# Attention 1's score products, one fill of two heads at a time or two fills of four heads

## The edit

`pe_scores1` does nothing for an odd fill. For an even fill `n` it waits until the bank pairs of `n` and `n + 1` are both free, and issues the eight matmuls of both fills: for each block of keys the four heads of the quad on four strips, one after the other, into the four banks. The semaphore is raised once per fill as before, after the last matmul of each. The odd fill's matmuls so stand one slot earlier in TensorE's order; the slots of all other work stay.

```diff
@@ -951,18 +951,25 @@
             return slice(PC * head, PC * (head + 1))
 
         def pe_scores1(eng, n):
-            h, quad, hp, kp = FILLS1[n]
-            b = pair_of["scores1", n]
+
+            if n % 2:
+                return
+            h, quad, _, kp = FILLS1[n]
+            both = [pair_of["scores1", n + hp] for hp in range(2)]
             wait_heads(eng, max(h, kp), 2, quad)
-            wait_bank(eng, 2 * b, 2 * b + 1)
+            for b in both:
+                wait_bank(eng, 2 * b, 2 * b + 1)
             for m in range(2):
                 kb = 2 * kp + m
-                for j in range(2):
-                    ins = eng.matmul(pair[b][:, j, cols(m)], mem1.k_st[strip(2 * hp + j), quad, kb * P:(kb + 1) * P], q_st[strip(2 * hp + j), quad, cols(h)],
-                                     start=(m == 0), stop=True, skip_group_check=True)
-            ins.then_inc(s1_ps, 1)
-            who = "act" if n in FILL_ON_ACT else "dve"
-            read_when(p1_ready[who], fills_taken(n + 1, who), 2 * b, 2 * b + 1)
+                for hp, b in enumerate(both):
+                    for j in range(2):
+                        ins = eng.matmul(pair[b][:, j, cols(m)], mem1.k_st[strip(2 * hp + j), quad, kb * P:(kb + 1) * P],
+                                         q_st[strip(2 * hp + j), quad, cols(h)], start=(m == 0), stop=True, skip_group_check=True)
+                    if m:
+                        ins.then_inc(s1_ps, 1)
+            for hp, b in enumerate(both):
+                who = "act" if n + hp in FILL_ON_ACT else "dve"
+                read_when(p1_ready[who], fills_taken(n + hp + 1, who), 2 * b, 2 * b + 1)
 
         def pe_pv1(eng, g):
             h, quad, _, kp = FILLS1[2 * g]
```

## The computation

```python
scores = jnp.einsum('bhqd,bhkd->bhqk', q, k) / jnp.sqrt(jnp.asarray(HD, q.dtype))
w = jax.nn.relu(scores)
return w / (jnp.sum(w, axis=-1, keepdims=True) + KERN_EPS)
...
out = jnp.einsum('bhqk,bhkd->bhqd', attn, v)
...
out = out @ w_out + b_out
y = x + out
...
return (y - mu) * jax.lax.rsqrt(var + LN_EPS) * gamma + beta
```

## Baseline

| | |
|---|---|
| time, median of 3 runs | 342.56 us (341.85 to 343.67) |
| time of the profiled execution | 340.76 us |
| span of its slowest core (core 3) | 339.0 us |
| PE busy | 297.5 us (88%) |
| VectorE busy | 235.2 us (69%) |
| ScalarE busy | 215.2 us (63%) |
| granted TensorE clock, mean of core 3 | 0.978 |
| score matmuls of attention 1 (L961) | 128, first start 243.4, last 277.9 us |
| PE in 243 to 283 us | 36.37 of 40.00 us busy, clock 1.00 |
| VectorE, ScalarE in 243 to 283 us | 24.81, 28.49 us busy |

### Its profile

The page is one execution under the profiler, slowest core; times in us unless marked ns, Lnnn a source line. Parts: engine busy times, 40 slices in busy tenths (PEclk is TensorE's granted clock), DMA queues, the critical chain, the costliest instruction groups (busy, mean ns, idle before and its releaser), DMA issues.

```text
span 339.0 us, 7331 instructions; the slowest of 8 cores (332.4 to 339.0 us)
## 1 busy us (share of the span) xinstructions
PE 297.5 (88%) x2388; PEld 252.5 (74%) x2388; DVE 235.2 (69%) x598; ACT 215.2 (63%) x416; POOL 101.3 (30%) x124
## 2 busy tenths in 40 slices
PE   2699999977999859698788999999989997999994
PEld 2578798966666638587677899999856555999994
DVE  2675487988877546377676778767755767897673
ACT  3674255646544634167646889777758794888882
POOL 4432022014221120044602262643430040735323
PEclk9999999999999996789999999999999999999999
DMA  6942305000000102738575130220000000200300
GB/s 134 291 134 52 76 19 106 3 0 3 2 0 2 46 4 66 148 90 214 139 174 135 55 119 1 65 65 0 2 0 2 2 3 31 97 2 26 117 3 15
DMA packets 18278, 20.72 MB, mean 61 GB/s; under 512 B 3650, under 2 KB 14274, under 8 KB 18242
## 3 DMA queue, kind: packets, MB, share of 16 engines
q1 hardware_dynamic: 18242, 20.25, 22.6%
HBM read 19.33 MB, written 0.92 MB: 60 GB/s over the span
## 4 chain that ended last, share of the span: by engine, by line
PE 59%; DVE 15%; issue 8%; DMA 7%; ACT 6%; POOL 4%; SPq 1%; POOLq 0%; ACTq 0%; DVEq 0%
PE pair L635 11%; PE pair L641 10%; PE pair L640 10%; PE pair L770 6%; DMA wb<-weights 4%; DVE rmax L1368 2%; PE pair L921 2%; PE pair L891 2%; PE bank L635 2%; PE bank L942 2%; PE bank L641 2%; PE bank L640 2%; PE bank L977 1%; DVE h_lo L1265 1%; PE pair L961 1%
## 5 line engine op out<-in xcount | busy, mean ns | idle before, releaser
L635 PE MATMUL pair<-xnT_hi,w_hi 128*128 128x256 f32 x226 | 77.1, 341 | 3.4 <-DVE w_lo L1154 3.1
L640 PE MATMUL pair<-xnT_lo,w_hi 128*128 128x256 f32 x218 | 62.9, 289 | 0.0
L641 PE MATMUL pair<-xnT_hi,w_lo 128*128 128x256 f32 x218 | 62.9, 289 | 0.0
L1265 DVE TENSOR_TENSOR h_lo<-hid,h_hi 128x512 fp32r<-128x512 f32 x56 | 43.6, 783 | 12.2 <-ACT h_hi L1088 11.7
L1084 ACT ACTIVATE hid<-pair,bias 128x256 f32<-128x256 f32 x104 | 47.3, 475 | 7.4 <-PE pair L641 5.7
L1080 ACT ACTIVATE gate<-pair,bias 128x256 f32<-128x256 f32 x64 | 29.2, 471 | 32.4 <-PE pair L641 24.9
L635 PEld LDWEIGHTS pair<-xnT_hi,w_hi 128*128 128x128 f32 x226 | 45.4, 201 | 5.7 <-issue 3.2
L770 PE MATMUL pair<-hid,w_down 128*128 128x256 f32 x128 | 40.0, 403 | 5.0 <-DVE hid L1259 4.7
L640 PEld LDWEIGHTS pair<-xnT_lo,w_hi 128*128 128x128 f32 x218 | 43.4, 199 | 1.2
L641 PEld LDWEIGHTS pair<-xnT_hi,w_lo 128*128 128x128 f32 x218 | 43.1, 198 | 0.0
L635 PE MATMUL pair<-h_hi,w_hi 128*128 128x256 f32 x128 | 37.8, 296 | 0.6 <-DVE h_lo L1265 0.3
(11 more groups left out here) (223 smaller groups left out, 675.9 us busy)
## 6 DMA issues: line engine op xcount, KB each, us to landing
wb<-weights SPq DMA_DIRECT2D x20, 256.0 KB, 5.0
stage<-in_w SPq DMA_DIRECT2D x16, 256.0 KB, 4.5
wb<-weights SPq DMA_DIRECT2D x8, 512.0 KB, 4.8
early<-in_w SPq DMA_DIRECT2D x8, 256.0 KB, 6.8
w_down<-in_w SPq DMA_DIRECT2D x4, 256.0 KB, 6.8
stage<-in_wa SPq DMA_DIRECT2D x4, 256.0 KB, 6.0
heads<-aT SPq DMA_DIRECT2D x2, 256.0 KB, 2.2
x<-in_x SPq DMA_DIRECT2D x2, 128.0 KB, 3.6
```

Of the source, the lines that this page charges most:

```text
L635: eng.matmul(o, w_hi_, v_hi, start=start, stop=False, **kw)
L640: eng.matmul(o, w_hi_, v_lo, start=False, stop=False, **kw)
L641: return eng.matmul(o, w_lo_, v_hi, start=False, stop=stop, **kw)
L1265: return eng.tensor_tensor(two(h_lo, m), hidden_pair(vt, p), two(h_hi, m).bitcast(F32), ALU.subtract)
```

## Forecast, written ahead of the run

The prediction took a chain passing from engine to engine, TensorE only one link, to bound the end. Delays of 0.4 to 0.6 us, with small returns from merged fills, summed to plus 0.5: 343.1 us, range 341.3 to 345.0.

## On the chip

Change in run time: +1.2%.

The changed kernel took 347.21 us (345.7 to 347.84, 4 runs) against 342.81 us in the runs beside it: a ratio of 1.0123, with a 95% interval of 1.0077 to 1.0169, or 4.4 us more. The profiled execution took 347.84 us; its slowest core had a span of 346.1 us.

The account below looks back on a forecast made before the run.

Parts of the forecast that it names:

- The step that two neighbouring fills already overlap: Score matmuls on TensorE: four take 0.42 us, eight in two adjacent fills only 0.45 us, so merging saves nothing there.
- The step that the fills standing apart would give back 3.4 us of TensorE time: Eight of sixteen pairs of fills stand apart; each gives back some 0.42 us, with little of it on the path.
- The step that the merged fill waits at the start for VectorE's read of a bank: Stage start: fill 0 waits until 244.31 instead of running at 243.42; 0.4 of 0.9 us returns, tail about 0.4 later.
- The step that the saved TensorE time becomes waiting in the middle: Fills 14 and 15 wait for the third of ScalarE's five relus; VectorE's eviction before the take-out comes perhaps 0.6 us later.
- The step that at the end the logits wait for VectorE: Stage end: the logits wait for a VectorE eviction (278.82) behind the same chain, so an earlier TensorE gains nothing.
- The way to a slower time that was named: Double fills leave one filled pair; an evicting engine idles 0.42 us on the path in five more pairs: 345.2 us; slower 0.22.

## Looking back

### Why the prediction was wrong

The main cause: TensorE works in program order, and the odd fills, pulled one slot ahead and tied to a double fill that waits for two of three bank pairs, now wait in front of products that are ready. TensorE's idle time in front of the score matmuls grew from 1.4 to 8.5 us. The stretch of attention 1, from the last-but-one combine of the FFN before to the transpose of the next router's weights, grew from 39.3 to 42.6 us by that alone, and to a mean of 43.9 us over the cores with the half clock that followed. These 4.6 us are close to the 4.4 us that the kernel lost. The forecast was 0.5 us more (343.1 us).

- The step that two neighbouring fills already overlap, so that four strips save nothing there, was right. Eight matmuls took 0.45 us before and 0.43 to 0.44 us after, and with the two fills' strips in series again the kernel stayed at 347.8 us with the same 42.6 us.
- The step that the fills standing apart would give back 3.4 us of TensorE time was right too: in the stretch TensorE was busy for 35.5 us before and for 32.2 us after at full clock. Its idle time grew by 6.5 us, twice as much.
- The step that the merged fill waits at the start for VectorE's read of a bank, and that the tail and the layer norm come about 0.4 us later, was right. The transpose behind the tail came 4.13 us after that read in place of 3.70.
- The step that the saved TensorE time becomes waiting in the middle, and the first half's take-out (VectorE's read of its value products) comes perhaps 0.6 us later, had the right mechanism and half the size. It came 1.26 us later (core 5: 23.79 in place of 22.53 us after the start of the stretch). Behind it came another 0.5 us, most of it because the copy of the turned output stood on ScalarE behind two relus and started 0.38 us after its input in place of 0.03; the layer norm's result for the next router was ready 1.8 us later (35.47 in place of 33.69 us), where the sum had 0.4 to 0.6.
- The step that at the end the logits wait for VectorE, so that an earlier TensorE gains nothing, is the one that failed. It took TensorE to be early there. It was late: the last double fill waited 1.31 us for a relu in front of a value product and of the layer norm's turn (its transpose on TensorE), which came 2.22 us after its input in place of 0.59. That is 1.6 us which the sum did not have; with the 1.8 us before it, it makes up the growth of the stretch at full clock. With four value products put in front of the waiting fills, the turn came 2.0 us earlier and the stretch fell to 41.2 us.
- The way to a slower time that was named was an evicting engine that idles 0.42 us in five more pairs, as each double fill leaves it only one filled pair, with 345.2 us. It came in part. At full clock ScalarE idled 9.7 us in front of its relus in place of 6.2. With both fills at the even slot and separate waits it idled 7.1 us and the stretch was 41.1 us. So the joint wait brought 2.5 us of this idling and 1.5 us of the stretch, and the order of the fills, which was not named, the other 1.8 us.
- The clock had no term. Six of eight cores ran part of the stretch at 1.2 GHz, which made their stretch 1.2 to 3.3 us longer; with extra products in TensorE's waits all eight cores stayed at 2.4 GHz and at 42.6 us.

In full clock, then: order 1.8, joint wait 1.5, and on the mean core 1.3 us of lost clock. The joint wait without the merged fills cost more: 355.3 us in all, and with its idle time filled a stretch of 45.1 us, 5.8 us more than before; moving and merging the odd fills gave back 2.5 of the 5.8. These parts are shown by the stretch and not by the totals, since the part ahead of the stretch varies by more and the slowest core counts: the kernels with stretches of 41.1 to 42.6 us at full clock took 346.2 to 347.8 us in no such order, and the changed kernel with its waits filled took 346.25 us, a ratio to the kernel before of 1.0122 where it was 1.0123 without.

The Trainium skill, in TensorEngine Tiling (Array Packing), section Performance Considerations, says that tiling speeds up TensorE but not the evacuation of PSUM. On the evacuation the trace agrees: one relu of a bank pair took 1026 ns before and 1025 ns after, and it is what most fills that waited were waiting for (6.4 of 8.5 us). The Trainium skill, in TensorE: Matmul & The Clock Gate, section "A second HAM failure mode: psum-queue depth-cycling", tells of a kernel whose TensorE idles shortly between groups of matmuls while it cycles through banks, and whose clock swings between its two levels for it. The runs here agree: 0.66 of the clock in two 5 us windows with the waits, 1.00 with the waits filled.

### What to carry to other kernels

Before merging two small groups of products, ask what will stand behind the merged group in TensorE's order when it waits: the price is not the matmuls but the ready work held back, and it is read where the next chain's input is ready and its product comes late. With three bank pairs, a group that takes two at once leaves one for the evicting engines; put ready products ahead of it (here this gave back 1.4 of 3.3 us), or leave the halves apart. And count the clock: in the stretch, waits that cost 3.3 us by themselves cost 4.6 us on the mean core with the clock that TensorE lost.

### What was not expected of the hardware

- A wait alone, with the same products in the same order, cost 12.5 us (355.29 against 342.83 us), and the granted clock fell to 0.75 to 0.87 in a 52 us window on all cores. With 36 extra products in the waits the clock was 1.00 and the time 348.64 us (one run): more work, 6.7 us less. Why that kernel lost so much more clock than the changed one, with waits of 6.5 us against 8.4 us, stays open.
- Of two cores of the changed kernel with the same idle time in TensorE (17.71 and 17.73 of 23 us busy, then 5.73 and 5.92 of 8 us), one fell twice to 1.2 GHz and the other stayed at 2.4 GHz; what decides between them stays open.
- Four matmuls on two strips cost 0.42 to 0.43 us to the next product, eight on four strips 0.43 to 0.44 us, and eight on two strips and then the other two 0.44 to 0.45 us: a second fill directly behind the first costs next to nothing, whichever way the strips are ordered.
